# Row tiles of 64 for the carried states of a Mamba-2 and MoE layer, the output weights scaled in four groups, and a new order of the middle stage

## The chip, the cores and the metric

The program runs on the 8 cores of one Trainium2 chip; each core computes 512 of the 4096 tokens. The metric is the device time of the slowest core in microseconds, as the median of several executions. The engines are named as the profile does: PE is TensorE's matmul, PEld its weight load, DVE is VectorE, ACT is ScalarE, POOL is GpSimd, SP is SyncE, whose queue issues all DMAs here.

## The reference, cut to what matters

One layer: a layer norm, then a state-space mixer (Mamba-2) and a mixture of experts side by side on the normed tokens, both added to the input.

```python
zxbcdt = (xn @ W_in + b_in) * mup            # z: 2048, xBC: 2048 + 2*256, dt: 32
xBC = silu(conv4(xBC) + conv_b)              # causal depthwise convolution, 4 taps
dt = softplus(dt + dt_bias); a = exp(-dt * exp(A_log))
state[t] = a[t] * state[t-1] + dt[t] * x[t] B[t]       # 32 heads of 64, state size 32, 8 groups of 4 heads
y = state[t] . C[t] + D_param * x
y = groupnorm(y * silu(z)) * norm_w          # 8 groups
mix = y @ W_out + b_out
ffn = sigmoid(xn @ W_sgate) * shared(xn) + sum over the top 2 of 8 experts
out = x + mix + ffn
```

Shared and expert units are gated: `silu(gate) * up`, then a down projection. The width of the model is 256.

## The kernel before

**Stages.** Weights and tokens are loaded first. The *middle stage* (about 31 to 204 us) interleaves two things: the experts, in 17 blocks of 128 inner units, and the projections, convolutions and silus of the mixer. A core also runs the 512 tokens before its own (the "previous" tokens), since it needs their final state. The *scan* (about 204 to 289 us) walks the own tokens in four chunks `q` of 128 and eight groups `g` each, 32 steps `s = 8 q + g`. The *tail* projects the other half of the gate `z`, norms the groups and multiplies by the output weights.

**Precision.** Most weights are split into a high and a low f16 part, and a product is three matmuls (lines L610, L611, L612). The products of the scan and of the output weights are f32, which the profile shows as two records for each matmul written.

**Order.** Every engine has its own queue, strictly in the order in which its program issues, and semaphores join them. In the middle stage each engine walks one list, `MAIN` (L106), and does its own part of each item:
- `feed p`: two projections of previous tokens (PE) and their evacuations (ACT); `conv p`: their taps (DVE, L1552); `silu p`, `turn p`: the silu (ACT) and the transposes (PE, L698); `states p`: the products that sum the previous state (PE, L711); `ends p`: the last columns are kept (POOL).
- `own p`, `own conv p`, `own silu p`: the same for the own tokens. `state`: the previous state is taken (DVE).
- `experts n`: gate and up projections (PE), silu of the gate (ACT); `inner n`: gate times up (DVE, L1649, L1655); `hidden high n`, `hidden low n`: the split of the result (ACT L1116, POOL L1313); `down n`: the down projection (PE).
- `high (w, i)`, `low (w, i)`: piece `i` of a weight is split by one copy on ACT and one operation on DVE (L1452). `split`, `split low`: the same by two copies on ACT (L1023, L1025) and a subtraction on POOL. `gram`, `norms`, `spread`, `scale`, `largest`: the scale of a weight.
- `route`, `dt`, `tail`, `weigh b`: routing, step sizes, decays, and the B rows weighted by them (DVE, L1601). `after x`: POOL waits for x.

PSUM has eight banks: two accumulators, three in turn for ACT (`a_bank`) and three in turn for DVE (`d_bank`). `d_slot(item)` makes PE wait until DVE has taken the item that was in the bank before.

**The scan.** `diff(s)` builds decay differences (PE, L805, L806), `decays(s)` exponentiates them (ACT, L1194), `weigh(s)` multiplies them by the products of C and B (DVE, L1740). At each odd `s` PE does a pair of groups: `carried` adds what the state at the start of the chunk gives (L843), `within` what the chunk's own tokens give (L854), and `take_y` adds the result to `D * x` (DVE, L1751). `carried` multiplies by `sbd`, a block diagonal: rows are 4 heads of 32 state entries, columns 4 heads of 64, and 128 columns of two heads are used at a time with all 128 rows. Between the pairs stand `x_tokens` (PE, L815) with `steps_x` (DVE, L1660), `states` (PE, L830) with `new_states` (DVE, L1727, L1729), the products of C and B (PE, L797), the scale and split of the gate weights (`Z_GRAM_AT`, `Z_SCALE_AT`, `Z_SPLIT_AT`; DVE L1452), the gate projections (`Z_AT`), the halves of the residual (`TOTAL_AT`) and the scaling of the output weights by `norm_w` (`OUT_NORM_AT`; DVE L1809). All of these are set by step numbers at the top of the file.

## Time and profile before

| | |
|---|---|
| median of the runs | 340.26 us (339.83 to 340.31, 3 runs) |
| the profiled execution, its own time | 341.13 us |
| its span on the profiled core (core 1, the slowest) | 339.3 us |
| spans of the 8 cores | 334.1 to 339.3 us |
| busy over the span: PE, PEld, DVE, ACT, POOL | 302.3, 194.0, 255.7, 200.7, 102.8 us |
| the chain that ended last, by engine | PE 69%, DVE 15%, DMA 7%, issue 3%, ACT 3% |

The profile lists for each engine when it was busy, with which line, and what ended a wait. Matmuls are pipelined: a record's duration holds latency, so the cost of a matmul in a stream is read from the distance of the records, as the chain gives it, not from its own duration. "PEclk" is the granted clock of TensorE as a share of 2.4 GHz.

### The profile page before, as it was taken

How to read it: one execution, taken by the hardware profiler on the slowest of the kernel's cores; microseconds unless marked ns; L12 is line 12 of the kernel's file. 1: busy time of each engine (PE TensorE's matmuls, PEld its weight loads, DVE VectorE, ACT ScalarE, POOL GpSimd, SP SyncE). 2: the span in 40 equal slices, each digit the busy share in tenths (PEclk: the TensorE clock that was granted, in tenths of full speed). 3: DMA queues.
4: the chain of work that ended last, by engine and by line, in shares of the span. 5: the costliest groups of instructions: out<-in, count | busy, mean ns of one | idle time of the engine just before them, and what ended most of it. 6: DMA issues, size and time to landing. Idle time of an engine off the chain costs nothing.

```text
span 339.3 us, 6306 instructions; the slowest of 8 cores (334.1 to 339.3 us)
## 1 busy us (share of the span) xinstructions
PE 302.3 (89%) x2423; PEld 194.0 (57%) x2423; DVE 255.7 (75%) x479; ACT 200.7 (59%) x375; POOL 102.8 (30%) x109
## 2 busy tenths in 40 slices
PE   0748987489899999999999899997979999999996
PEld 0715744126455555444444459996957887456884
DVE  3069798987997677889998848879999554964443
ACT  1268073468989989785957355377562577961000
POOL 2130210232523464173314153235532130630300
PEclk9969897959999999989989999999997999998989
DMA  7998400000000000010000282138001010000001
GB/s 205 314 338 270 190 2 0 0 0 3 0 2 1 2 3 1 17 47 0 2 1 0 54 238 85 32 56 257 18 15 33 3 33 0 2 1 0 2 0 62
DMA packets 8157, 19.41 MB, mean 57 GB/s; under 512 B 1024, under 2 KB 5728, under 8 KB 7232
## 3 DMA queue, kind: packets, MB, share of 16 engines
q1 hardware_dynamic: 8128, 19.01, 18.2%
q8 instruction: 19, 0.31, 0.4%
q14 instruction: 10, 0.08, 0.1%
HBM read 17.96 MB, written 1.05 MB: 56 GB/s over the span
## 4 chain that ended last, share of the span: by engine, by line
PE 69%; DVE 15%; DMA 7%; issue 3%; ACT 3%; SPq 2%; POOL 1%; DVEq 0%; ACTq 0%; POOLq 0%
PE bank L610 11%; PE bank L611 10%; PE bank L612 10%; PE bank L994 9%; DMA xbc<-w_gu 7%; PE bank L854 4%; PE bank L843 4%; PE bank L660 3%; DVE late L1552 2%; PE bank L698 2%; PE bank L815 2%; PE bank L797 2%; DVE gu_l L1809 2%; PE bank L805 2%; PE bank L806 2%
## 5 line engine op out<-in xcount | busy, mean ns | idle before, releaser
L1552 DVE SCALAR_TENSOR_TENSOR arena<-arena,parm 128x512 f32<-128x512 f32 x45 | 34.8, 819 | 5.1 <-ACT arena L1053 4.3
L1052 ACT ACTIVATE arena<-bank,ev_bias,ev_scale 128x512 f32<-128x512 f32 x29 | 22.8, 786 | 21.8 <-PE bank L612 14.4
L610 PE MATMUL bank<-xh,gu_h 128*128 128x512 f16 (+1 forms) x68 | 27.5, 405 | 5.1 <-DVE arena L1649 5.0
L1194 ACT ACTIVATE late<-bank,da 128x128 f32<-128x128 f32 x64 | 17.6, 379 | 23.1 <-PE bank L806 23.1
L1552 DVE SCALAR_TENSOR_TENSOR late<-arena,parm,late 128x512 f32<-128x512 f32 x42 | 30.2, 767 | 1.0 <-ACT late L1053 1.0
L994 PE MATMUL bank<-gu_l,xbc 128*128 128x256 f32 x128 | 30.8, 404 | 0.0
L994 PEld LDWEIGHTS bank<-gu_l,xbc 128*128 128x128 f32 x128 | 25.8, 203 | 4.9 <-issue 0.8
L611 PE MATMUL bank<-xl,gu_h 128*128 128x512 f16 (+1 forms) x68 | 27.7, 407 | 0.0
L612 PE MATMUL bank<-xh,gu_l 128*128 128x512 f16 (+1 forms) x68 | 27.7, 407 | 0.0
L1751 DVE SCALAR_TENSOR_TENSOR xbc<-xbc,parm,bank 128x128 f32<-128x128 f32 x64 | 19.2, 341 | 9.9 <-PE bank L854 9.4
L1782 DVE SCALAR_TENSOR_TENSOR wd_l<-bank,gv,wd_l 128x256 f32<-128x256 f32 x32 | 14.0, 480 | 16.2 <-PE bank L994 15.4
L1313 POOL TENSOR_TENSOR arena<-arena 128x512 f16<-128x512 f32 (+1 forms) x9 | 12.3, 1374 | 34.4 <-ACT arena L1116 25.6
L843 PE MATMUL bank<-arena 128*128 128x128 f32 x128 | 19.0, 291 | 3.5 <-DVE arena L1660 2.4
L610 PE MATMUL bank<-late,wx_h 128*128 128x512 f16 (+1 forms) x40 | 16.6, 423 | 5.6 <-DVE wx_l L1452 4.9
L1322 POOL TENSOR_TENSOR arena<-sc,cf 128x1024 f32<-128x1024 f32 x8 | 15.1, 1893 | 20.3 <-DVE sc L1729 15.6
L1552 DVE SCALAR_TENSOR_TENSOR late<-late,parm 128x512 f32<-128x512 f32 x27 | 21.1, 780 | 0.0
L1194 ACT ACTIVATE arena<-bank,da 128x128 f32<-128x128 f32 x64 | 17.7, 385 | 4.1 <-PE bank L806 4.1
L660 PE MATMUL bank<-xbc 128*128 128x128 bf16 (+1 forms) x110 | 10.1, 250 | 11.1 <-DMA xbc<-w_x 9.8
L1649 DVE SCALAR_TENSOR_TENSOR arena<-bank,in_scale,arena 128x512 f32<-128x512 f32 (+1 forms) x17 | 12.7, 745 | 9.4 <-PE bank L612 6.4
L843 PEld LDWEIGHTS bank<-arena 128*128 128x128 f32 x128 | 16.6, 197 | 5.1 <-DVE arena L1660 2.9
L1053 ACT ACTIVATE late<-bank,late 128x512 f32<-128x512 f32 x23 | 18.2, 790 | 0.0
L1137 ACT ACTIVATE arena<-bank,down_s 128x512 f32<-128x512 f32 (+1 forms) x17 | 11.8, 692 | 9.0 <-PE bank L612 8.9
(259 smaller groups left out, 802.1 us busy)
## 6 DMA issues: line engine op xcount, KB each, us to landing
xbc<-w_x SPq DMA_DIRECT2D x4, 640.0 KB, 9.8
xbc<-w_down SPq DMA_DIRECT2D x1, 2176.0 KB, 8.8
arena<-c_rows SPq DMA_DIRECT2D x32, 64.0 KB, 2.4
gu_h<-w_z SPq DMA_DIRECT2D x1, 2048.0 KB, 11.2
gu_l<-w_out SPq DMA_DIRECT2D x1, 2048.0 KB, 11.8
xbc<-w_gu SPq DMA_DIRECT2D x1, 1152.0 KB, 23.1
arena<-x SPq DMA_DIRECT2D x2, 512.0 KB, 8.0
xbc<-w_gu SPq DMA_DIRECT2D x1, 1024.0 KB, 14.3
```

The source lines that it names most:

```text
L610: mm(o, wh, rh, start=start, stop=False)
L611: mm(o, wh, rl, start=False, stop=False)
L612: return mm(o, wl, rh, start=False, stop=stop)
L660: last = mm(b[0:m, 0:m], w, w, start=i == 0 and k == 0, stop=i == PIECES[j] - 1 and k + P >= width, skip_group_check=True)
L843: mm(b[:, span(pr)], sbd[:, g, pr * P:(pr + 1) * P], crep[:, g, :], start=pr == 0, stop=False, skip_group_check=True)
L994: last = mm(b[:, j * D:(j + 1) * D], xbc[:, n, span(2 * k + j)], wo[:, n, :], start=n == 2 * g, stop=n == 2 * g + 1)
L1052: fn(u[n % RU][:, TAPS - 1:UW], b[:, :], ACT.Identity, bias=ev_bias[:, j:j + 1], scale=ev_scale[:, j:j + 1])
L1053: ins = fn(acc[n % RACC], b[:, :], ACT.Identity, bias=tap_bias[:, k:k + 1], scale=tap_scale[:, k:k + 1])
L1194: ins = fn(lb[s % 4][:, span(h)], b[:, span(h)], ACT.Exp, bias=da_own[:, q, 4 * g + h:4 * g + h + 1])
L1322: gp.tensor_tensor(sbd[:, 4 * b:4 * b + 4, :].rearrange("p g (h w) -> p g h w", h=4), sc[:, 4 * b:4 * b + 4, :].unsqueeze(2).broadcast_to( ...
L1552: ins = v.scalar_tensor_tensor(a, uu[:, j:j + TT], w, a, ALU.mult, ALU.add)
L1751: ins = v.scalar_tensor_tensor(xx, xx, d_par[:, 2 * g + k:2 * g + k + 1], b[:, span(k)], ALU.mult, ALU.add)
```

## The change

- **Row tiles.** `carried` takes both groups of a pair. For each group it multiplies rows 0 to 63 of `sbd` (two heads) into one bank and rows 64 to 127 (the other two heads) into another. A bank therefore holds the same half of the heads for both groups of the pair. `within`, `take_y`, `gate_y` and the wait in `weigh` follow the new layout; `within` signals its two banks one after the other.
- **Output weights.** The sixteen scalings by `norm_w` are done in four groups of four, after steps 17, 19, 21 and 23, not all after step 15; the output products wait for four signals.
- **Step numbers of the scan.** The gram of the gate weights moves from 5 to 3, the first half of the residual from 5 to 3, the second from 21 to 31, the splits on ACT from 8, 9, 11, 13 to 7, 11, 13, 14 (on DVE from 9, 11, 13, 15 to 9, 13, 15, 15), the gate projections 2 to 4 earlier by one or two steps, the gates of the first half from 31 to 29.
- **Order of the middle stage.** `MAIN` is a new permutation of the same work, with one difference: the last piece of the gate and up weights, (WGU, 3), is split by `high` and `low` and no longer by `split` and `split low`.

```diff
--- before.py
+++ after.py
@@ -67,15 +67,15 @@
 DOWN_LAG = 4
 
 
-Z_GRAM_AT, Z_SCALE_AT, Z_SPLIT_AT = 5, 7, (8, 9, 11, 13)
+Z_GRAM_AT, Z_SCALE_AT, Z_SPLIT_AT = 3, 7, (7, 11, 13, 14)
 STATES_AT, X_AT = 3, {3: [0, 1], 5: [2], 7: [3]}
-OUT_NORM_AT = 15
-TOTAL_AT = {5: 0, 21: 1}
+OUT_NORM_AT = 17
+TOTAL_AT = {3: 0, 31: 1}
 
 
 Z_AHEAD = NX // 2
-Z_AT = {18: 0, 19: 1, 21: 2, 22: 3, 26: 4, 27: 5, 28: 6, 29: 7}
-GATES_AT = 31
+Z_AT = {18: 0, 19: 1, 20: 2, 21: 3, 24: 4, 27: 5, 28: 6, 29: 7}
+GATES_AT = 29
 
 WX, WGU, WDOWN, WZ = range(4)
 PIECES = {WX: CHUNKS, WGU: 4, WDOWN: 4, WZ: 4}
@@ -104,41 +104,40 @@
 
 
 MAIN = [
-    ("after", ("conv", 1)), ("ends", 0), ("feed", 0), ("conv", 0), ("feed", 1), ("tokens", 1), ("gram", WGU),
-    ("norms", WGU), ("spread", WGU), ("conv", 1), ("scale", WGU), ("small", 0), ("take small", 0), ("high", (WGU, 0)),
-    ("feed", 2), ("exp", 0), ("low", (WGU, 0)), ("gram", WDOWN), ("experts", 0), ("norms", WDOWN), ("route", 0),
-    ("inner", 0), ("dt", 0), ("conv", 2), ("largest", WGU), ("tokens low", 1), ("ends", 1), ("experts", 1),
-    ("silu", 0), ("inner", 1), ("high", (WGU, 1)), ("hidden high", 0), ("silu", 1), ("high", (WGU, 2)),
-    ("spread", WDOWN), ("scale", WDOWN), ("turn", 0), ("feed", 3), ("hidden high", 1), ("experts", 2), ("feed", 4),
-    ("low", (WGU, 2)), ("low", (WGU, 1)), ("hidden low", 0), ("ends", 2), ("largest", WDOWN), ("hidden low", 1),
-    ("ends", 3), ("inner", 2), ("turn", 1), ("split", (WDOWN, 0)), ("conv", 3), ("tail", 0), ("take tail", 0),
-    ("two banks", 0), ("experts", 3), ("inner", 3), ("tail decay", 0), ("split low", (WDOWN, 0)),
-    ("split low", (WDOWN, 1)), ("ends", 4), ("hidden low", 2), ("ends", 5), ("after", ("inner", 4)),
-    ("hidden low", 3), ("weigh b", 0), ("split", (WDOWN, 1)), ("hidden high", 2), ("high", (WDOWN, 2)), ("feed", 5),
-    ("silu", 2), ("experts", 4), ("conv", 4), ("inner", 4), ("states", 1), ("down", 0), ("down", 1),
-    ("hidden high", 3), ("turn", 2), ("hidden high", 4), ("conv", 5), ("experts", 5), ("silu", 3), ("inner", 5),
-    ("states", 2), ("turn", 3), ("feed", 6), ("hidden high", 5), ("down", 2), ("high", (WDOWN, 3)), ("feed", 7),
...
+    ("ends", 0), ("feed", 0), ("conv", 0), ("feed", 1), ("tokens", 1), ("gram", WGU), ("norms", WGU), ("spread", WGU),
+    ("conv", 1), ("scale", WGU), ("small", 0), ("take small", 0), ("high", (WGU, 0)), ("low", (WGU, 0)),
+    ("gram", WDOWN), ("exp", 0), ("experts", 0), ("norms", WDOWN), ("route", 0), ("inner", 0), ("dt", 0),
+    ("after", ("conv", 1)), ("largest", WGU), ("tokens low", 1), ("ends", 1), ("hidden low", 0), ("ends", 2),
+    ("turn", 0), ("silu", 0), ("silu", 1), ("hidden high", 0), ("high", (WGU, 1)), ("experts", 1), ("inner", 1),
+    ("spread", WDOWN), ("feed", 2), ("feed", 3), ("high", (WGU, 2)), ("scale", WDOWN), ("hidden high", 1),
+    ("experts", 2), ("silu", 2), ("conv", 2), ("inner", 2), ("tail", 0), ("turn", 1), ("take tail", 0),
+    ("low", (WGU, 1)), ("low", (WGU, 2)), ("largest", WDOWN), ("hidden low", 1), ("ends", 3), ("after", ("conv", 3)),
+    ("hidden low", 2), ("after", ("conv", 0)), ("ends", 4), ("conv", 3), ("feed", 4), ("tail decay", 0),
+    ("hidden high", 2), ("experts", 3), ("inner", 3), ("hidden low", 3), ("split low", (WDOWN, 0)),
+    ("after", ("inner", 4)), ("hidden low", 4), ("ends", 5), ("weigh b", 0), ("split", (WDOWN, 0)), ("experts", 4),
+    ("silu", 3), ("hidden high", 3), ("split", (WDOWN, 1)), ("inner", 4), ("feed", 5), ("two banks", 0), ("turn", 2),
+    ("conv", 4), ("states", 1), ("down", 0), ("experts", 5), ("high", (WDOWN, 2)), ("inner", 5), ("feed", 6),
+    ("silu", 4), ("silu", 5), ("high", (WDOWN, 3)), ("hidden high", 4), ("turn", 3), ("down", 1), ("states", 2),
+    ("down", 2), ("conv", 5), ("low", (WDOWN, 3)), ("low", (WDOWN, 2)), ("conv", 6), ("experts", 6), ("inner", 6),
+    ("high", (WGU, 3)), ("states", 3), ("turn", 4), ("hidden high", 5), ("hidden low", 5), ("after", ("conv", 5)),
...
+    ("hidden low", 14), ("inner", 16), ("hidden low", 15), ("hidden high", 15), ("experts", 16),
 ]
 
 
@@ -835,25 +834,30 @@
             def carried(s):
 
                 q, g = divmod(s, G)
-                b = d_slot(("y", s))
+                banks = [d_slot(("y", s)), d_slot(("y", s + 1))]
                 if g % 4 == 0:
                     pe.wait_ge(s_cs.sem, s_cs.at((q, g // 4)))
                     pe.wait_ge(s_sbd.sem, s_sbd.at((q - 1, g // 4)))
+                for k in range(2):
+                    for pr in range(2):
+                        rows = slice(2 * S * pr, 2 * S * (pr + 1))
+                        mm(banks[pr][:, span(k)], sbd[rows, g + k, pr * P:(pr + 1) * P], crep[rows, g + k, :], start=k == 0,
+                           stop=False, skip_group_check=True)
+
+            def within(s):
+
+                g = s % G
                 for pr in range(2):
-                    mm(b[:, span(pr)], sbd[:, g, pr * P:(pr + 1) * P], crep[:, g, :], start=pr == 0, stop=False,
-                       skip_group_check=True)
-
-            def within(s):
-
-                g = s % G
-                b = d_bank[d_bank_of[("y", s)]]
-                pe.wait_ge(s_m.sem, s_m.at(s))
-                for pr in range(2):
-                    for e in range(2):
-                        h = 2 * pr + e
-                        last = mm(b[HP * e:HP * (e + 1), span(pr)], xd[:, (4 * g + h) * HP:(4 * g + h + 1) * HP],
-                                  mb[s % 4][:, span(h)], start=False, stop=True, skip_group_check=True)
-                last.then_inc(d_full.sem, 1)
+                    b = d_bank[d_bank_of[("y", s + pr)]]
+                    for k in range(2):
+                        if pr == 0:
+                            pe.wait_ge(s_m.sem, s_m.at(s + k))
+                        for e in range(2):
+                            h = 2 * pr + e
+                            last = mm(b[HP * e:HP * (e + 1), span(k)],
+                                      xd[:, (4 * (g + k) + h) * HP:(4 * (g + k) + h + 1) * HP],
+                                      mb[(s + k) % 4][:, span(h)], start=False, stop=True, skip_group_check=True)
+                    last.then_inc(d_full.sem, 1)
 
             def turn_result(k):
 
@@ -937,9 +941,7 @@
                 if s % 2 == 0:
                     continue
                 carried(s - 1)
-                carried(s)
                 within(s - 1)
-                within(s)
                 if s == 1:
                     b_tokens(0)
                 if s == Z_GRAM_AT:
@@ -1001,7 +1003,7 @@
                 if n == Z_AHEAD + 7:
                     turn_sums(0)
                 gate_input(n)
-            pe.wait_ge(s_normed, 1)
+            pe.wait_ge(s_normed, 4)
             for g in range(G):
                 for k in range(2):
                     times_w_out(g, k)
@@ -1735,7 +1737,7 @@
                 dve.wait_ge(a_done.sem, a_done.at(("diff", s)))
                 dve.wait_ge(s_g.sem, s_g.at((q, g // 4)))
                 if s >= 4:
-                    dve.wait_ge(d_full.sem, d_full.at(("y", s - 4)))
+                    dve.wait_ge(d_full.sem, d_full.at(("y", (s - 4) | 1)))
                 k = g % 4
                 v.tensor_tensor(mb[s % 4].rearrange("p (h i) -> p h i", h=4),
                                 lb[s % 4].rearrange("p (h i) -> p h i", h=4),
@@ -1744,11 +1746,12 @@
 
             def take_y(s):
 
-                q, g = divmod(s, G)
+                q, pr = s // G, s % 2
                 b = taken(("y", s))
                 for k in range(2):
-                    xx = xbc[:, 2 * g + k, span(q)]
-                    ins = v.scalar_tensor_tensor(xx, xx, d_par[:, 2 * g + k:2 * g + k + 1], b[:, span(k)],
+                    n = 2 * (s % G - pr + k) + pr
+                    xx = xbc[:, n, span(q)]
+                    ins = v.scalar_tensor_tensor(xx, xx, d_par[:, n:n + 1], b[:, span(k)],
                                                  ALU.mult, ALU.add)
                 ins.then_inc(d_done.sem, 1)
 
@@ -1756,7 +1759,7 @@
 
                 for n in blocks:
                     dve.wait_ge(s_gate.sem, s_gate.at(n)) if n < Z_AHEAD else dve.wait_ge(a_done.sem, a_done.at(("z", n)))
-                    dve.wait_ge(d_done.sem, d_done.at(("y", G * (Q - 1) + n // 2)))
+                    dve.wait_ge(d_done.sem, d_done.at(("y", G * (Q - 1) + n // 4 * 2 + n % 2)))
                     v.tensor_tensor(xbc[:, n, :], xbc[:, n, :], sz[n], ALU.mult).then_inc(s_y.sem, 1)
 
             def group_squares(k):
@@ -1803,9 +1806,10 @@
                 for i, at in enumerate(Z_SPLIT_AT):
                     if s == (at + 1) // 2 * 2 + 1:
                         split_low(WZ, i, s_lo_z)
-                if s == OUT_NORM_AT:
+                if 0 <= s - OUT_NORM_AT < NX // 2:
                     dve.wait_ge(s_raw_out, 16)
-                    for n in range(NX):
+                    o = (s - OUT_NORM_AT) // 2 * 4
+                    for n in range(o, o + 4):
                         ins = v.tensor_scalar(wo[:, n, :], wo[:, n, :], norm_w[:, n:n + 1], None, ALU.mult)
                     ins.then_inc(s_normed, 1)
                 if s in TOTAL_AT:
```

## Rows read from the trace of the kernel before

**Rows 1.** Busy time by stage: from:to, length, busy PE, PEld, DVE, ACT, POOL, PEclk, DMA share, GB/s

```profile
31.70:92.00 60.30, 50.07 (x331) 28.34 (x332) 53.27 (x106) 35.08 (x46) 15.70 (x21) 0.86 0.10 38
92.00:140.00 48.00, 47.44 (x427) 25.21 (x424) 37.97 (x54) 42.92 (x70) 17.91 (x20) 0.99 0.01 2
140.00:190.00 50.00, 49.00 (x246) 21.98 (x244) 45.64 (x67) 37.47 (x61) 17.37 (x22) 0.93 0.03 11
...
204.50:289.10 84.60, 79.70 (x1029) 67.84 (x1029) 67.03 (x144) 49.44 (x143) 27.60 (x20) 0.98 0.19 51
289.10:339.30 50.20, 46.83 (x218) 32.45 (x216) 28.24 (x55) 14.41 (x25) 12.06 (x6) 0.92 0.03 11
```

**Rows 2.** The same columns, the scan's second half in two stretches

```profile
232.00:256.00 24.00, 19.10 (x203) 15.59 (x196) 23.76 (x48) 13.29 (x38) 10.78 (x8) 0.98 0.22 69
256.00:289.10 33.10, 33.10 (x389) 26.80 (x390) 20.18 (x48) 19.68 (x53) 6.32 (x4) 0.96 0.07 18
```

**Rows 3.** Timeline of PE and DVE and chain, 236 to 259: start, length, line

```profile
236.71 1.31 PE L843 MATMUL bank<-arena 128*128 128x128 f32 x8 [0.93 <-DVE sc L1729]
254.62 0.95 PE L843 MATMUL bank<-arena 128*128 128x128 f32 x4 [2.38 <-DVE arena L1660]
247.04 6.93 DVE L1809 TENSOR_SCALAR gu_l<-gu_l,parm 128x256 f32<-128x256 f32 x16
256.96 1.72 PE bank L854 x16
```

**Rows 4.** The chain: start, length, line, number of records

```profile
204.49 0.95 PE bank L843 x8
205.44 1.02 PE bank L854 x16
210.91 1.03 PE bank L830 x64
36.50 3.50 PE bank L647 x32
```

**Rows 5.** The chain where the last expert block begins

```profile
200.53 0.22 PE bank L612
200.75 0.32 PE bank L610
```

**Rows 6.** DMA issues of SP (start), and issues by size with us to landing

```profile
194.48 0.43 SPq L581 DMA_DIRECT2D gu_h<-w_z  x1
202.18 0.35 SPq L583 DMA_DIRECT2D wd_l<-x  x1
...
gu_h<-w_z SPq DMA_DIRECT2D x1, 2048.0 KB, 11.2
wd_l<-x SPq DMA_DIRECT2D x1, 512.0 KB, 4.8
```

**Rows 7.** Timeline of ACT and DVE around the splits of the gate and up weights

```profile
110.68 2.28 ACT L1023 ACTIVATE xbc<-xbc,up_s 128x2304 f32<-128x2304 f32 x1
112.99 2.12 ACT L1025 ACTIVATE gu_h<-xbc 128x2304 f16<-128x2304 f32 x1
120.00 4.07 DVE L1552 SCALAR_TENSOR_TENSOR arena<-arena,parm 128x512 f32<-128x512 f32 x6 [4.28 <-ACT arena L1053]
70.67 2.35 DVE L1452 SCALAR_TENSOR_TENSOR gu_l<-wd_l,up_s,gu_h 128x2048 f16<-128x2048 f32 x1
```

**Rows 8.** Timeline of PE and DVE, 63 to 90; a window of PE with its clock

```profile
68.05 0.61 PE L610 MATMUL bank<-xh,gu_h 128*128 128x512 f16 x1 [5.03 <-DVE arena L1649]
89.77 0.65 PE L711 MATMUL bank<-out_t,arena 128*32 128x64 f32 x32 [1.14 <-DVE arena L1601]
...
68.00:77.00 9.00, 8.25 (x19) 0.50 0.00 0
...
63.27 4.06 DVE L1552 SCALAR_TENSOR_TENSOR late<-arena,parm,late 128x512 f32<-128x512 f32 x6
83.06 0.75 DVE L1649 SCALAR_TENSOR_TENSOR arena<-bank,in_scale,arena 128x512 f32<-128x512 f32 x1 [2.02 <-PE bank L612]
```

More of the change, by code:

```diff
@@ L127 @@
-    ("inner", 8), ("turn", 7), ("hidden high", 7), ("inner", 9), ("own conv", 1), ("state", 0), ("silu", 8),
-    ("experts", 9), ("hidden high", 8), ("own silu", 0), ("turn", 8), ("states", 7), ("down", 5), ("own", 2),
-    ("own conv", 2), ("hidden low", 7), ("states", 8), ("down", 6), ("own silu", 1), ("hidden high", 9),
-    ("hidden low", 8), ("after", ("inner", 8)), ("own", 3), ("experts", 10), ("inner", 10), ("own silu", 2),
-    ("own", 4), ("three banks", 0), ("hidden low", 9), ("own conv", 3), ("inner", 11), ("own conv", 4),
@@ new lines @@
+    ("after", ("conv", 4)), ("split low", (WDOWN, 1)), ("ends", 6), ("after", ("inner", 5)), ("hidden low", 6),
+    ("ends", 7), ("ends", 8), ("feed", 7), ("turn", 5), ("silu", 6), ("states", 4), ("down", 3), ("hidden high", 6),
+    ("experts", 7), ("conv", 7), ("inner", 7), ("states", 5), ("turn", 6), ("feed", 8), ("silu", 7), ("down", 4),
+    ("experts", 8), ("hidden high", 7), ("conv", 8), ("inner", 8), ("low", (WGU, 3)), ("hidden low", 7), ("turn", 7),
+    ("states", 6), ("own", 0), ("own conv", 0), ("hidden low", 8), ("hidden high", 8), ("own", 1), ("experts", 9),
@@ new lines @@
+    ("silu", 8), ("own conv", 1), ("inner", 9), ("own conv", 2), ("own conv", 3), ("state", 0), ("down", 5),
+    ("states", 7), ("turn", 8), ("own", 2), ("own silu", 0), ("after", ("inner", 6)), ("own", 3), ("hidden high", 9),
+    ("experts", 10), ("own", 4), ("own silu", 1), ("states", 8), ("down", 6), ("inner", 10), ("own", 5), ("down", 7),
+    ("own conv", 4), ("inner", 11), ("own silu", 2), ("own silu", 3), ("hidden high", 10), ("hidden low", 9),
+    ("three banks", 0), ("own conv", 5), ("experts", 11), ("after", ("own conv", 4)), ("experts", 12),
@@ L142 @@
+    ("own silu", 8), ("hidden high", 13), ("hidden low", 13), ("inner", 14), ("down", 11), ("own conv", 9),
+    ("down", 12), ("hidden high", 14), ("experts", 15), ("inner", 15), ("cum", 0), ("take cum", 0), ("own silu", 9),
+    ("hidden low", 14), ("inner", 16), ("hidden low", 15), ("hidden high", 15), ("experts", 16),
 ]
```

21 lines of the change are left out of this document (5 added, 16 removed).

## The prediction, before the result was known

> **What bounds the kernel now.** I read first the table of busy time by stage [rows 1]. In the prefix of the middle stage (31.7 to 92 us) TensorE works 50.1 of 60.3 us at a mean granted clock of 0.86. From 92 to 140 and from 140 to 190 it works 47.4 of 48.0 and 49.0 of 50.0: it is the bound there. In the scan (204.5 to 289.1) it works 79.7 of 84.6, in the tail 46.8 of 50.2.
>
> Then I split the scan [rows 2]. From 232 to 256 TensorE works 19.1 of 24.0 while VectorE works 23.8 of 24.0: here VectorE sets the pace. All of the scan's 4.9 us of idle TensorE lies in this stretch; in the other 60.6 us TensorE never rests. From 256 to the end VectorE works only 20.2 of 33.1.
>
> The waits say what VectorE was late with [rows 3]. The carried products at 236.71 waited for the new state (L1729). Those at 254.62 waited 2.38 us for `steps_x` (L1660), which stands in VectorE's queue behind sixteen scalings of the output weights: one block of 6.93 us from 247.04. What follows the wait runs slowly too: the within products at 256.96 take 1.72 us where they take 1.02 elsewhere [rows 3, 4].
>
> **Row tiles (carried, within, take_y).** The carried products of a pair of groups are 8 records, 0.95 us; the within products are 16 records, 1.02 us [rows 4]. The count stays 8: the old product contracts 128 rows of a block diagonal of which half is zero, the new one contracts the 64 rows that are not, and two neighbours use different halves of the array and different banks. The trace has no such row tile, so I bound its price:
> - Lower end: half of the within products' 1.02 us, 0.51 us. They have the same moving width (128 columns, f32) and alternate two column halves of the array in the same order, at 64 ns a record against 119 for the carried.
> - Upper end of the products: the weights may remain the limit. The small products move only 41 columns against 128 columns of f32 weights and still cost 3.50/32 = 109 ns each [rows 4]. Eight such loads are 0.87 us.
> - A change of tile height: where the last expert block goes from 128 to 64 rows, its first matmul takes 0.32 us instead of 0.22 [rows 5]. I add 0.10 for each pair.
>
> I take 0.51 + 0.10 = 0.61 us, a gain of 0.34, because the state products with four column tiles of 32 need 1.03/64 = 16 ns a record [rows 4], less than a quarter of 109 (27 ns): loads into different parts of the array do overlap, at least by columns. If the loads do not overlap by rows, the price is 0.97, a loss of 0.02; nothing lower than 0.51 + 0 seems open, a gain of 0.44, and 0.95 + 0.10, a loss of 0.10, is the other end. The gain counts where TensorE is the bound: 12 of the 16 pairs lie outside 232 to 256. 12 x 0.34 = **4.1 us** (range -1.2 to 5.3).
>
> The Trainium skill, "TensorE: Matmul & The Clock Gate", section "LDWEIGHTS (loading the stationary operand)", says that a load's time goes by its columns, and that 32 rows take as long as 128. The small products agree with 109 ns for 128 columns; by that rule alone the carried products would stay near 0.87 us and the edit would be worth nothing, the first rival below.
>
> Both banks of a pair are now claimed before the first carried product, and the first of them is full only when both weighted decays are there. Neither is late: a bank's earlier user is the pair before, and VectorE's queue has both `weigh` ahead of the `take_y` that it feeds. Cost nothing; if it were not covered, half the carried products, 0.3 us a pair. `take_y` keeps its two operations.
>
> **Output weights in four groups.** The block of 6.93 us after pair 15 goes; 1.73 us stand after each of pairs 17, 19, 21 and 23. What TensorE loses to it now: its wait begins at 254.62 - 2.38 = 252.24 and the within products end at 258.68, which is 6.44 us for 0.95 + 1.02 of work, so **4.5 us** are lost. The groups fall where VectorE has room: 20.2 + 6.9 = 27.1 of 33.1 us [rows 2], and the first two stand under two gate products each. Gain 4.5; if the groups make VectorE late again at 19, 21 and 23, only the bare wait of 2.4 is gained.
>
> **The rest of the scan.** The gram of the gate weights at 3 instead of 5 needs them in memory: issued at 194.48, landed 11.2 later, 205.7, before the second pair (208.9). The first half of the residual at 3 needs x: 202.18 + 4.8 = 207.0 [rows 6]. Both move TensorE work from one saturated pair to another: nothing. The second half goes from 21 to 31, again within saturated TensorE time: nothing. `GATES_AT` 29 instead of 31 changes no order, since ScalarE has nothing at 30 and 31: nothing. The splits keep their number in VectorE's bound stretch (9, 13, 15, 15 for 9, 11, 13, 15): nothing. But ScalarE now waits for the scale of the gate weights at 7, ahead of the decays of group 10: a copy of 1024 elements, by the copy of 2304 in 2.12 us [rows 7] some 0.94, of which VectorE hides half behind its own work. I charge **0.5 us** (0 to 1).
>
> **The middle stage.** What decides lies before 92 us. In the present order VectorE runs the step sizes, then `conv 2` (4.06 us), then `inner 1`, and TensorE stands 5.03 us until it [rows 8]; after that its clock is at 0.50, the lower level, for 9 us. The new order puts `inner 1` and the scale of the down weights ahead of `conv 2`, and gives TensorE `feed 2` and `feed 3` behind `experts 1`, so that the wait ends 4 us sooner and is filled with other work. But that gain does not survive whole: VectorE has the same work up to the weighted B rows, for which TensorE waits at 89.77, and its only long idle time on the way is 2.02 us at 81 to 83 [rows 8]. So **2.0 us** is what can reach 92. There the new order asks the same products of a saturated TensorE, so I carry the 2.0 to the end. Most it could be: the 5.03 + 1.14 us of waits shown, and some of the slow clock, 7 us. Least: one new wait as long as the 5.03, a loss of 5.
>
> The last gate/up piece goes from ScalarE and GpSimd (two copies, 2.28 + 2.12 us, and a subtraction there) to one copy and one operation on VectorE, 2.35 x 2304/2048 = 2.64 us [rows 7]. In the present order VectorE stands 4.28 us behind exactly those copies; that covers the 2.64. Cost nothing with that cover, 2.64 without.
>
> **Sum.** 4.1 + 4.5 - 0.5 + 2.0 = 10.1 us less. Against the profiled execution's 341.1 us that is 331.0; it lies 0.9 above the median of the runs, 340.3, from which I get **330.2 us**.
>
> **Rivals.**
> - *The weight loads stay the bound of the carried products* (0.97 for 0.95). For it: 109 ns at 41 columns. Against it: 16 ns with four column tiles. The 4.1 us go: 334.3.
> - *The groups of output weights stall the pairs again.* For it: each group stands ahead of the new state and of `steps_x` in VectorE's queue. Against it: 6 us of room. 2.1 us less gain: 332.3.
> - *The middle stage gains nothing*, since TensorE runs into VectorE a block later (`experts 4` waits for `inner 3`). Gain 8.1: 332.2; with a new wait of 2 us, 334.2.
> - *Slower: VectorE becomes the bound of the middle's second half.* From 140 to 190 it works 45.6 of 50 us [rows 1], and the new order gives it 2.64 us more. A pair's taps cost 4.06 us. When the own tokens' taps run two pairs later against TensorE than now, 8.1 us, the scan's gain is gone; from there it is slower, and three pairs, 12.2 us, give 340.3 - 8.1 + 12.2 = 344.4. Against it: VectorE idles 10 us between 92 and 140.
> - *No change*: the middle's loss just eats the scan's gain: 340.
>
> **How the numbers follow.** Forecast as summed 0.45 (its own range 328 to 332). Weight loads 0.20; groups stall 0.10; middle gains nothing 0.12; slower 0.09; no change 0.04. A difference under 0.2%, 0.7 us, cannot be told from none. Faster by more: 0.87; within: 0.04; slower: 0.09. For the range: the slower cases and no change are 0.13 above it; it reaches over the first three rivals (334.3) with the bounds of the middle, up to 336.5, and down to 325.5 for a middle stage that gains most of its 7.
>
> **What would show it.** Right: carried records of a pair in about 0.6 us of the chain, 64 rows high; no TensorE wait for L1660 near pair 19, and the scan in about 76.5 us instead of 84.6; four short groups of L1809; the first state product near 87.6. Wrong: carried records still near 0.95 us; TensorE idle behind L1809 or L1727 at pairs 21 or 23; or a scan that begins later than 204.5, which would put the error in the middle stage.

## The result and the profile after

| | before | after |
|---|---|---|
| median of four runs | 340.28 us | 331.12 us |
| profiled execution, own time | 341.13 us | 331.13 us |
| its span on the profiled core | 339.3 us (core 1) | 329.3 us (core 5) |
| first carried product, median of 8 cores | 204.2 us | 202.1 us |
| scan, first carried to last within, median of 8 cores | 84.5 us | 76.6 us |

The medians differ by 9.2 us, where 10.1 were forecast; the ratio is 0.9749 (95%: 0.971 to 0.9787). The scan starts 2.1 us sooner and is 7.9 us shorter. On four cores of before the tail after the scan runs at a lower granted clock (0.92 to 0.95, on the others 0.99 and 1.00), so tails are not compared. Times here and below are medians of the executions outside the chip's slower state, in which the cores of a die show a lower clock.

In the profile after, line numbers are shifted by one to four: carried L844, within L857, `take_y` L1754, `steps_x` L1662, the scaling of the output weights L1813.

The windows of the kernel after answer to [rows 1, 2]. Columns: from:to, length, busy time of PE, PEld, DVE, ACT, POOL with their counts, PEclk, DMA share, GB/s.

```profile
31.60:92.00 60.40, 50.71 (x342) 30.39 (x343) 54.91 (x110) 38.94 (x53) 12.80 (x17) 0.86 0.11 39
92.00:140.00 48.00, 47.76 (x426) 25.12 (x425) 44.41 (x53) 38.98 (x62) 18.94 (x22) 1.00 0.01 2
140.00:188.00 48.00, 44.88 (x241) 21.18 (x240) 46.71 (x68) 37.03 (x61) 15.77 (x20) 0.98 0.03 12
203.70:281.90 78.20, 74.27 (x1025) 60.41 (x1024) 65.31 (x143) 49.02 (x142) 27.76 (x20) 0.98 0.20 53
...
222.00:247.00 25.00, 21.43 (x311) 18.36 (x309) 22.11 (x44) 15.90 (x46) 12.21 (x8) 0.93 0.46 117
247.00:281.90 34.90, 34.54 (x428) 25.67 (x425) 27.60 (x68) 23.62 (x63) 9.80 (x7) 1.00 0.06 17
```

TensorE's weight loads in the scan fall from 67.8 to 60.4 us. Of its idle time in the scan 3.9 us remain, nearly all before 247; this core's scan takes 78.1 us, that of the seven others 76.5 to 76.7. After 247 it rests 0.4 us although VectorE now has 27.6 us of work there: the groups found room.

The chain of the kernel after, in the scan, answers to [rows 4]. Columns: start, length, line, records.

```profile
251.69 0.65 PE bank L844 x8
252.33 1.02 PE bank L857 x16
```

A carried pair takes 0.65 us (0.95 before), a within pair still 1.02.

VectorE's timeline of the kernel after shows the four groups that replace the block of [rows 3]: start, length, line.

```profile
250.19 1.92 DVE L1813 TENSOR_SCALAR gu_l<-gu_l,parm 128x256 f32<-128x256 f32 x4
...
254.60 1.13 DVE L1813 TENSOR_SCALAR gu_l<-gu_l,parm 128x256 f32<-128x256 f32 x4
...
261.85 2.14 DVE L1813 TENSOR_SCALAR gu_l<-gu_l,parm 128x256 f32<-128x256 f32 x4
...
266.75 1.23 DVE L1813 TENSOR_SCALAR gu_l<-gu_l,parm 128x256 f32<-128x256 f32 x4
```

TensorE's waits between 31 and 92 us of the kernel after, longest first, answer to [rows 8]. Columns: line, what it waited for, total us, times, longest.

```profile
PE bank L697 <- ACT arena L1055: 2.7, 1, 2.7
PE bank L609 <- ACT out_t L1080: 2.2, 1, 2.2
PE bank L609 <- DVE gu_l L1454: 1.9, 1, 1.9
PE bank L762 <- DVE arena L1651: 1.2, 1, 1.2
```

The wait of 5.03 us (5.0 to 6.8 on the eight cores of before) is gone and its time reappears as several waits that end on ScalarE, a weight split and an `inner`. The 2.2 us for ScalarE stand on all eight cores of after. The longest wait differs: on six cores it is 2.9 us for `inner 3` (L1651), and only on two, this one among them, is it one for ScalarE (2.7 and 3.1 us).

### The profile page after: what moved, and what is told of

Same layout as the page of the kernel before. It is cut to its first block, busy times and chain, and to the rows that moved or that the text cites. A ratio compares the mean times of both kernels' runs of the same rounds, so it can differ in the third digit from the quotient of the medians.

```text
span 329.3 us, 6318 instructions; the slowest of 8 cores (325.0 to 329.3 us)
## 1 busy us (share of the span) xinstructions
PE 291.3 (88%) x2423; PEld 185.9 (56%) x2423; DVE 261.7 (79%) x480; ACT 199.5 (61%) x374; POOL 102.3 (31%) x108
## 4 chain that ended last, share of the span: by engine, by line
PE 47%; DVE 28%; issue 7%; DMA 7%; ACT 6%; SPq 2%; POOL 1%; DVEq 0%; ACTq 0%; POOLq 0%
DVE late L1554 11%; PE bank L996 8%; DMA xbc<-w_gu 7%; PE bank L609 6%; PE bank L610 6%; PE bank L611 6%; DVE arena L1554 5%; PE bank L857 4%; PE bank L844 3%; PE bank L814 2%; DVE arena L1651 2%; PE bank L659 2%; PE bank L796 2%; PE bank L804 2%; PE bank L805 2%
## 5 line engine op out<-in xcount | busy, mean ns | idle before, releaser
L1554 DVE SCALAR_TENSOR_TENSOR late<-arena,parm,late 128x512 f32<-128x512 f32 x42 | 34.8, 876 | 0.0
L609 PE MATMUL bank<-xh,gu_h 128*128 128x512 f16 (+1 forms) x68 | 28.3, 416 | 2.0 <-DVE gu_l L1454 1.9
L996 PE MATMUL bank<-gu_l,xbc 128*128 128x256 f32 x128 | 28.2, 380 | 0.0
L996 PEld LDWEIGHTS bank<-gu_l,xbc 128*128 128x128 f32 x128 | 24.2, 190 | 4.1 <-DVE wd_l L1785 0.8
L1754 DVE SCALAR_TENSOR_TENSOR xbc<-xbc,parm,bank 128x128 f32<-128x128 f32 x64 | 19.1, 339 | 6.3 <-PE bank L857 6.3
L659 PE MATMUL bank<-xbc 128*128 128x128 bf16 (+1 forms) x110 | 11.3, 268 | 12.4 <-DMA xbc<-w_x 10.6
L609 PE MATMUL bank<-late,wx_h 128*128 128x512 f16 (+1 forms) x40 | 15.0, 381 | 7.1 <-DVE wx_l L1454 4.9
L804 PE MATMUL bank<-cb 128*128 128x128 bf16 x128 | 17.7, 224 | 0.9 <-ACT late L1196 0.9
L1315 POOL TENSOR_TENSOR late<-arena,late 128x512 f16<-128x512 f32 x8 | 10.5, 1311 | 23.5 <-ACT late L1118 11.8
L805 PE MATMUL bank<-cumb,cb 96*128 96x128 bf16 x128 | 17.8, 224 | 0.0
L1375 POOL TENSOR_TENSOR arena<-arena 128x512 f32<-128x512 f32 x8 | 10.8, 1356 | 21.2 <-ACT arena L1184 18.1
## 6 DMA issues: line engine op xcount, KB each, us to landing
xbc<-w_x SPq DMA_DIRECT2D x4, 640.0 KB, 10.7
```

Of the source, the lines that this page charges most:

```text
L609: mm(o, wh, rh, start=start, stop=False)
L804: mm(b[:, span(h)], identb, maskneg, start=True, stop=False, skip_group_check=True)
L805: last = mm(b[:, span(h)], sel[H][:, 4 * g + h:4 * g + h + 1].broadcast_to([96, P]), cumb[:, span(q)], start=False, stop=True, skip_group_ ...
L996: last = mm(b[:, j * D:(j + 1) * D], xbc[:, n, span(2 * k + j)], wo[:, n, :], start=n == 2 * g, stop=n == 2 * g + 1)
L1315: gp.tensor_tensor(hl[f % DOWN_LAG][0:m, :], hin[f % 2][0:m, :], hh[f % DOWN_LAG][0:m, :], ALU.subtract).then_inc(s_hl.sem, 1)
L1554: ins = v.scalar_tensor_tensor(a, uu[:, j:j + TT], w, a, ALU.mult, ALU.add)
```

## The experiments

Each ran in five rounds beside the kernel before on its chip (medians of before 338.99, 339.31 and 338.98 us in the three batches). "Scan" is the median over the 8 cores of the profiled execution. Where the text gives a difference in time without its source, it is the ratio's share of 339 us.

| kernel | what it is | us | ratio (95%) | scan |
|---|---|---|---|---|
| tiles_only | before + row tiles | 339.03 | 0.9988 (0.9961 to 1.0016) | 83.6 |
| groups_only | before + four groups | 333.80 | 0.9848 (0.9814 to 0.9882) | 79.6 |
| order_only | before + new `MAIN` | 337.64 | 0.9958 (0.9936 to 0.9981) | 84.4 |
| steps_only | before + new step numbers | 340.19 | 1.0043 (1.0017 to 1.0069) | 85.4 |
| no_tiles | after, row tiles undone | 332.29 | 0.9794 (0.9773 to 0.9816) | 79.3 |
| claim_early | before, both banks claimed first | 342.00 | 1.0092 (1.0062 to 1.0123) | 86.9 |
| halves_in_turn | after, one half's products first | 330.30 | 0.9731 (0.971 to 0.9753) | 76.6 |
| splits_by_need | after, two splits moved late | 329.44 | 0.9705 (0.9682 to 0.9728) | 75.2 |
| same_half | after, all on rows 0 to 63 | 335.19 | 0.9894 (0.9869 to 0.9919) | 82.1 |
| old_order | after, `MAIN` undone | 331.21 | 0.9772 (0.9749 to 0.9795) | 76.5 |
| no_groups | after, one block | 336.89 | 0.9926 (0.9897 to 0.9954) | 83.6 |
| splits_later | splits_by_need, first two later too | 328.25 | 0.9676 (0.9653 to 0.9698) | 74.0 |

Where in the scan the time goes is read from the distance between the starts of the carried products of successive pairs (us, median over the 8 cores, from TensorE's timelines; a pair is named by its odd step; six of the fifteen distances):

| pair to pair | 9, 11 | 11, 13 | 15, 17 | 17, 19 | 19, 21 | 21, 23 |
|---|---|---|---|---|---|---|
| before | 4.18 | 7.38 | 3.52 | 9.31 | 8.34 | 6.34 |
| tiles_only | 4.49 | 7.62 | 3.31 | 10.29 | 8.51 | 6.09 |
| groups_only | 4.18 | 7.37 | 3.52 | 6.77 | 6.20 | 6.34 |
| steps_only | 5.12 | 6.16 | 3.52 | 10.66 | 9.85 | 4.61 |
| claim_early | 4.58 | 7.61 | 3.59 | 10.43 | 7.82 | 6.34 |
| no_groups | 5.12 | 6.62 | 3.86 | 11.00 | 9.58 | 4.36 |
| no_tiles | 5.11 | 6.16 | 3.52 | 7.19 | 7.49 | 4.61 |
| after | 5.12 | 6.62 | 3.87 | 6.47 | 7.24 | 4.36 |
| splits_later | 4.49 | 5.22 | 3.31 | 6.47 | 7.24 | 4.36 |

**Row tiles alone.** `carried`, `within`, `take_y`, `gate_y` and the wait in `weigh` of after, all else of before:

```diff
-                b = d_slot(("y", s))
+                banks = [d_slot(("y", s)), d_slot(("y", s + 1))]
...
+                        mm(banks[pr][:, span(k)], sbd[rows, g + k, pr * P:(pr + 1) * P], crep[rows, g + k, :], start=k == 0,
...
```

> The kernel before with the row tiles alone. By the sum of the prediction, at the 0.65 us a pair that the changed kernel shows (0.30 less): 12 pairs in which TensorE is the bound, 3.6 us, so 336.7. Rival (the gain is swallowed, since VectorE sets the pace at pairs 11 to 19 and the pairs before only run into that stretch): only the six pairs after 19 count, 1.8 us, 338.5.

No gain in time that can be measured, which neither the sum nor its rival expected, although the records are as cheap as in after; the scan is 0.9 us shorter. The distance to pair 19 grows by 0.98 us. TensorE's timeline of tiles_only, core 6, at pair 19 (start, length, line, form, in brackets the idle time before it and what ended it):

```profile
254.86 1.23 PE L845 MATMUL bank<-arena 64*128 64x128 f32 x8 [3.76 <-DVE xbc L1755]
256.02 1.97 PE L858 MATMUL bank<-late,arena 128*64 128x128 f32 x16
```

The window there (PEclk is the third figure from the end):

```profile
254.00:258.00 4.00, 3.14 (x28) 2.62 (x32) 3.24 (x10) 0.00 (x0) 0.00 (x0) 0.50 0.02 4
```

The same place of the kernel before, core 6:

```profile
254.03 0.71 PE L843 MATMUL bank<-arena 128*128 128x128 f32 x4 [2.38 <-DVE arena L1660]
255.15 0.71 PE L843 MATMUL bank<-arena 128*128 128x128 f32 x4 [0.40 <-DVE xbc L1751]
255.79 1.09 PE L854 MATMUL bank<-late,arena 128*64 128x128 f32 x16
```

Before, the first half of the carried products starts when its own bank is free. With both banks claimed, TensorE idles in one piece until a `take_y` behind the block, 3.76 us, and then runs at 0.50, the lower level of 1.2 GHz. In tiles_only all 8 cores show a mean clock under 0.85 between 256 and 260 us. The clock does not tell the two kernels apart, though: core 6 is one of three cores of before on which it stays up there, and over all cores the distance from pair 19 to 21 is 8.34 us in before and 8.51 in tiles_only.

**Claiming both banks, without the tiles.** This tests that reading by itself:

```diff
                 b = d_slot(("y", s))
+                if s % 2 == 0:
+                    d_slot(("y", s + 1))
```

> The kernel before, except that TensorE claims both banks of a pair ahead of its first carried product; products and layout are the old ones. Theory (in the kernel with tiles alone the first carried product of pair 19 waited until both banks were free, and the longer idle time brought the lower clock): TensorE stands 3.7 us instead of 2.4 before pair 19, its clock goes to 0.5 behind it, and the time is 2 to 3 us above the kernel before. Rival (the tiles themselves run slowly there, or the lower clock was chance): within 0.7 us of the kernel before.

Slower by 0.92%, 3.1 us, about as expected, and by 2.4 of scan. TensorE's timeline, core 6:

```profile
214.00 1.13 PE L845 MATMUL bank<-arena 128*128 128x128 f32 x8 [0.38 <-DVE arena L1662]
...
229.55 1.13 PE L845 MATMUL bank<-arena 128*128 128x128 f32 x8 [0.24 <-DVE xbc L1753]
...
242.66 1.13 PE L845 MATMUL bank<-arena 128*128 128x128 f32 x8 [0.36 <-DVE arena L1662]
...
256.68 1.60 PE L845 MATMUL bank<-arena 128*128 128x128 f32 x8 [3.49 <-DVE xbc L1753]
258.22 1.98 PE L856 MATMUL bank<-late,arena 128*64 128x128 f32 x16
```

The early claim costs 1.1 us at pair 19 and 0.2 to 0.5 in the distances to pairs 5, 11, 13, 15 and 31. The clock falls behind pair 19, as expected, but the next distance, 7.82, is not longer than the 8.34 of before, so the lower clock is no part of the price that these medians show. Pairs 5, 11 and 15 are the first rows above, which are not waits in before: the second bank is late there, and in two of them its user was not the pair before but `x_tokens`, whose bank `steps_x` (L1662) empties. tiles_only claims early too, and its scan is 3.3 us shorter than that of claim_early: the cheaper products give back what the claim takes, and 0.9 more.

**Output weights alone, and everything without them.**

```diff
-                if s == OUT_NORM_AT:
+                if 0 <= s - OUT_NORM_AT < NX // 2:
                     dve.wait_ge(s_raw_out, 16)
-                    for n in range(NX):
+                    o = (s - OUT_NORM_AT) // 2 * 4
+                    for n in range(o, o + 4):
```

> The kernel before with the output weights in four groups alone. By the sum of the prediction: 4.5 us less, 335.8, with no wait for L1660 before pair 19. Rival (the groups stall the pairs at 19, 21 and 23 again): 2.4 us less, 337.9, with TensorE waits for L1727, L1729 or L1660 in these pairs.

no_groups is after with the old loop at step 15 and one signal:

```diff
-OUT_NORM_AT = 17
+OUT_NORM_AT = 15
```

> The changed kernel with the sixteen scalings of the output weights in one block after step 15 again. Theory (tiles and groups interact: with both banks claimed at once the block makes TensorE stand longer and brings the lower clock): 7 to 8 us slower than the changed kernel, 338.5, not the 5.2 us that the groups gained alone; TensorE idle nearly 4 us before pair 19 and a clock near 0.5 behind it. Rival (the two add up): 5 us slower, 336.

Alone the groups give 5.2 us of time, 4.9 of scan. Taken out of after they cost 6.0 us of time (0.9926 beside 0.9749), between the 7 to 8 expected and the rival's 5, and 7.0 of scan (76.6 to 83.6). Two things make this difference of 2.1 in the scan. The larger is the new step numbers: with them and without the tiles the groups are worth 6.1 (85.4 in steps_only, 79.3 in no_tiles, whose `MAIN` leaves the scan alone, see below). Two splits of the gate weights now stand ahead of the block, not one, and TensorE waits 3.3 us at pair 19 and not 2.4. VectorE's timeline of steps_only, core 6:

```profile
246.33 2.47 DVE L1452 SCALAR_TENSOR_TENSOR late<-gu_h,up_s,late 128x1024 f16<-128x1024 f32 x2
248.72 6.94 DVE L1809 TENSOR_SCALAR gu_l<-gu_l,parm 128x256 f32<-128x256 f32 x16
```

The other 0.9 comes with the tiles and their claim of both banks. TensorE's timeline of no_groups, core 6:

```profile
253.15 1.23 PE L844 MATMUL bank<-arena 64*128 64x128 f32 x8 [4.47 <-DVE xbc L1754]
254.30 1.97 PE L857 MATMUL bank<-late,arena 128*64 128x128 f32 x16
```

In after and in groups_only no wait stands at pair 19. Their timelines, core 6, groups_only and then after:

```profile
252.49 1.05 PE L843 MATMUL bank<-arena 128*128 128x128 f32 x8
```

```profile
248.35 0.71 PE L844 MATMUL bank<-arena 64*128 64x128 f32 x8
```

So the block was the trouble, and both the new step numbers and the early claim made it worse. The tiles are worth 0.9 us of scan in the kernel before, 1.8 with the new step numbers (steps_only to no_groups), and 2.7 with the block gone as well.

**The middle stage alone, and everything without it.** The two lists swapped; one line of each:

```diff
-    ("after", ("conv", 1)), ("ends", 0), ("feed", 0), ("conv", 0), ("feed", 1), ("tokens", 1), ("gram", WGU),
+    ("ends", 0), ("feed", 0), ("conv", 0), ("feed", 1), ("tokens", 1), ("gram", WGU), ("norms", WGU), ("spread", WGU),
```

> The kernel before with the new order of the middle stage alone. By the sum of the prediction: 2.0 us less, 338.3, the first state product some 1 us and the scan some 2 us earlier, and the scan's length unchanged. Rival (the shorter middle stage of the changed kernel is chance between executions or comes from the slow clock): within 0.7 us of the kernel before.

> The changed kernel with the old order of the middle stage. Theory: the order alone gave 1.4 us and its effect lies before the scan, so this is 1.4 to 2 us slower than the changed kernel, 332.8, with the same scan of 76.6 us. Rival (order and scan interact as tiles and groups do): 4 us or more, or nothing.

order_only is 1.4 us faster. old_order was expected to be 1.4 to 2 us slower than after; its ratio of 0.9772 beside 0.9749 is 0.8 us and lies within the intervals, so undoing the order doesn't show in the time. The cores' own starts of the scan scatter by up to 3 us within one execution (200.9 to 203.7 in after), and the slowest sets the time. Over more profiles it shows: the median start of the scan averages 202.1 us in eight kernels with the new list (after, order_only, no_tiles, halves_in_turn, splits_by_need, same_half, no_groups, splits_later) and 203.8 in six with the old one. I take 1.4 to 1.7 us.

**The step numbers alone, and everything without the tiles.**

```diff
-Z_GRAM_AT, Z_SCALE_AT, Z_SPLIT_AT = 5, 7, (8, 9, 11, 13)
+Z_GRAM_AT, Z_SCALE_AT, Z_SPLIT_AT = 3, 7, (7, 11, 13, 14)
```

> The kernel before with the step numbers alone (gram and first half of the residual at 3, second half at 31, splits, gate projections, gates). By the sum of the prediction: 0.5 us more from ScalarE's wait at step 7, 340.8. Rival (the earlier gate projections and the split moved away from pair 11 shorten the stretch in which VectorE sets the pace): 1 us less, 339.3.

> The changed kernel without the row tiles (old carried, within and take_y). Theory: alone the tiles gained nothing only because they lengthened the wait behind the one block of output weights; without that block they are worth 0.3 us in each pair where TensorE is the bound, so this is some 3 us slower than the changed kernel, 334, its scan 79.5 instead of 76.6. Rival: the tiles are worth nothing in the changed kernel either, 331.

In the old kernel the new numbers cost 1.5 us, where 0.5 was expected, and 0.9 of scan: the second split ahead of the block is shown above. With the groups they gain 0.3 (79.6 in groups_only, 79.3 in no_tiles; `MAIN` leaves the scan alone, 84.5 and 84.4). no_tiles is 2.7 us longer in the scan than after: that is what the tiles are worth. In time it is 2.0 us behind halves_in_turn, which ran in its batch and has the scan of after (see below). By the distances on core 6 the tiles save 1.15 us from pair 1 to 9 (four times 0.29), 1.33 from 19 to 29 (five times 0.27), 0.44 from pair 31 to the last within product, and nothing from 9 to 19 (0.12 longer) and from 29 to 31 (0.09 longer). The windows of that stretch, core 6, after and then no_tiles:

```profile
226.00:245.00 19.00, 16.42 (x263) 14.25 (x261) 18.23 (x33) 13.05 (x38) 10.08 (x7) 1.00 0.37 100
```

```profile
226.00:245.00 19.00, 17.93 (x262) 16.09 (x263) 18.29 (x34) 13.17 (x38) 10.04 (x7) 1.00 0.29 94
```

VectorE has the same 18.2 and 18.3 of 19.0 us; TensorE's 1.5 us less becomes idle time. Its timeline in after, core 6, shows where it stands:

```profile
233.00 0.71 PE L844 MATMUL bank<-arena 64*128 64x128 f32 x8 [0.39 <-DVE arena L1662]
...
238.01 0.71 PE L844 MATMUL bank<-arena 64*128 64x128 f32 x8 [0.36 <-DVE arena L1662]
...
241.88 0.71 PE L844 MATMUL bank<-arena 64*128 64x128 f32 x8 [0.62 <-DVE xbc L1754]
```

**Why a row tile is cheaper.** In the first kernel the four products of a pair run half by half and no longer alternate; in the second all use rows 0 to 63 of the weights and of C.

```diff
-                for k in range(2):
-                    for pr in range(2):
+                for pr in range(2):
+                    for k in range(2):
```

> The changed kernel with the carried products of a pair in another order: both groups of rows 0 to 63 first, then both of rows 64 to 127. Same products, same banks. If the gain comes from neighbours that use different halves of the array at once, only one of the four matmuls has such a neighbour beside it: 0.65 us a pair becomes about 0.85 to 0.95, and the time is 2 to 3 us above the changed kernel, 333.5. Rival (64 rows load or run faster by themselves): still 0.65 us, 331.

```diff
-                        rows = slice(2 * S * pr, 2 * S * (pr + 1))
+                        rows = slice(0, 2 * S)
```

> The changed kernel with all carried products of a pair on rows 0 to 63 (the heads of rows 64 to 127 get the wrong rows, so the output differs; the number, shape and banks of the products are the same). If the gain needs both halves of the array at work at once, nothing overlaps here: 0.65 us a pair becomes about 0.95 to 1.05, the scan about 3 us longer, 334. Rival (a product of 64 rows is cheaper by itself, for example because its weights load faster): still 0.65 us, 331.

The chain of halves_in_turn, a carried pair:

```profile
253.81 0.65 PE bank L844 x8
```

The chain of same_half:

```profile
203.42 1.09 PE bank L844 x8
204.50 1.02 PE bank L857 x16
```

halves_in_turn missed its expectation: I took alternation between neighbours to be what makes loads overlap, and 0.65 us stays 0.65 with four records in a row on one half. same_half settles the rest: 1.09 us for 8 records of 64 rows is more than the 0.95 of the full height, and its scan is 5.5 us longer, where some 3 were expected. So 64 rows are no cheaper by themselves; all of the gain is that the two halves work side by side, whatever their order.

The starts of the single records in the traces (medians of the pairs at full clock) say the same. From the second record on, one follows the other by 112 ns in before and in same_half alike; the 0.14 us that same_half has over before lie at the beginning of the pair, where the height of the products changes. In after and in halves_in_turn the records start in twos, 7 and 13 ns apart, and one two follows the other by 112 ns. In halves_in_turn products of the second half thus start beside those of the first, although they stand behind them in the program. This is read from the distances; a record does not name its half.

**Gate-weight splits.** Only two of the four pieces are needed for the gates projected during the scan. Both kernels below do the other two late, on ScalarE at steps 24 and 26, on VectorE at 25 and 27, with a wait for them ahead of the second half of the gates; the second also moves the first two behind pair 11.

```diff
-Z_GRAM_AT, Z_SCALE_AT, Z_SPLIT_AT = 3, 7, (7, 11, 13, 14)
+Z_GRAM_AT, Z_SCALE_AT, Z_SPLIT_AT = 3, 7, (8, 11, 24, 26)
+Z_PIECE = (0, 2, 1, 3)
...
-                        pe.wait_ge(s_lo_z, PIECES[WZ])
+                        pe.wait_ge(s_lo_z, 2)
```

> The changed kernel, with the four pieces of the gate weights split when they are needed: the first gates' two pieces at steps 8 and 11 on ScalarE (9 and 13 on VectorE), the two of the second half's gates at 24 and 26 (25 and 27). ScalarE's wait for the scale moves behind the decays of group 10. Theory (VectorE sets the pace from pair 7 to 17 and has room after pair 21): two splits of 1.3 us and the wait of 0.5 us leave that stretch, some 3 us less than the changed kernel, 328. Rival (TensorE's own work bounds this stretch as soon as VectorE is relieved, or ScalarE does): under 1 us.

```diff
-Z_GRAM_AT, Z_SCALE_AT, Z_SPLIT_AT = 3, 7, (8, 11, 24, 26)
+Z_GRAM_AT, Z_SCALE_AT, Z_SPLIT_AT = 3, 7, (11, 13, 24, 26)
```

> As the kernel that splits the gate weights when they are needed, with the first two pieces at 11 and 13 on ScalarE (13 and 15 on VectorE) and not at 8 and 11. Theory (VectorE is behind from pair 7 on and the wait shows first at pair 13, where new state and two step products must come first): one split less ahead of pair 13 takes 1 us more away, 328. Rival (what is taken before pair 13 is waited for at pairs 15 and 17): within 0.5 us of that kernel, 329.5.

The first takes 1.4 us off the scan, half of the 3 that were expected, the second 2.6. ScalarE's wait for the scale shows in the kernel after as TensorE's waits for the decays (timeline):

```profile
226.52 0.23 PE L804 MATMUL bank<-cb 128*128 128x128 bf16 x1 [0.51 <-ACT late L1196]
...
227.55 0.23 PE L804 MATMUL bank<-cb 128*128 128x128 bf16 x1 [0.40 <-ACT late L1196]
```

Without it the distance from pair 9 to 11 is 4.49 us in splits_by_need where it was 5.12. With the first pieces later as well, 11 to 13 falls from 6.42 in splits_by_need (6.62 in after) to 5.22. Compare the windows of core 6, about from pair 7 to pair 17, after and then splits_later:

```profile
217.70:242.00 24.30, 20.82 (x315) 17.79 (x316) 21.85 (x47) 16.68 (x50) 12.42 (x9) 1.00 0.44 117
```

```profile
219.00:240.00 21.00, 19.64 (x306) 17.14 (x304) 19.28 (x43) 14.01 (x44) 10.39 (x9) 1.00 0.37 128
```

Idle TensorE shrinks from 3.5 to 1.4 us; the second window ends 1.2 us ahead of pair 17, and up to there, over the same 315 records, it is 1.4 as well. splits_later is the fastest kernel of all, 10.7 us under before in its batch (338.98 to 328.25).

## Why the prediction was right, and where it was not

The time, 331.1 us, lies 0.9 from the forecast, and the scan takes 76.6 us where 76.5 was written. That agreement is partly luck, a cancelling of errors. The measured terms follow one path from before to after, by groups_only and no_tiles; the parts interact, so another path divides the same sum differently.

| term | predicted | measured in the scan or its start |
|---|---|---|
| row tiles | 4.1 | 2.7 (79.3 - 76.6) |
| output weights | 4.5 | 4.9 (84.5 - 79.6) |
| step numbers | -0.5 | 0.3 (79.6 - 79.3) |
| middle stage | 2.0 | 1.4 to 1.7 |
| sum | 10.1 | 9.3 to 9.6; the time 9.2 |

- **Row tiles, 4.1 us.** The mis-sized term. The price of a pair was close (0.61, measured 0.65; the change of tile height in it, put at 0.10, is 0.14 by same_half beside before). The pairs at which it counts were not 12: the five distances from 9 to 19, which VectorE sets, and the one from 29 to 31, at which TensorE waits 0.36 us for a bank, give back 0.2 together. Nine distances at 0.28 and the 0.44 behind pair 31 make 2.9, less 0.2: 2.7.
- **The reason behind 0.61.** Half right. Products of different row halves overlap (0.65 against 1.09 in same_half). That neighbours must differ was wrong (halves_in_turn). The first rival's rule is one of the Trainium skill: "TensorE: Matmul & The Clock Gate", section "LDWEIGHTS (loading the stationary operand)", says that fewer rows load no faster. The trace agrees for one half by itself: 112 ns from record to record at 64 rows, as at 128. The Trainium skill, "TensorE: Matmul & The Clock Gate", section "The mechanism", says that loads overlap running matmuls only when the row groups differ. For row halves the trace agrees, 0.65 us on two beside 1.09 on one; the state products, four column tiles over the same rows at 16 ns a record [rows 4], overlap too, so the "only" does not hold for columns here.
- **"Both banks claimed: cost nothing".** The step that failed. I held that a bank's earlier user is the pair before; it can be `x_tokens`, and at pair 19 of the kernel before the `steps_x` and the `take_y` that empty the two banks stand behind the block. claim_early prices it at 3.1 us of time and 2.4 of scan, and it is why tiles_only gains nothing in time. The forecast of the whole held because the groups remove the block. The bound that I gave for it, 0.3 us a pair, is near what the five other pairs lose (0.2 to 0.5), not what pair 19 does (1.1).
- **Output weights, 4.5 us.** Right in place and nearly in size: no wait near pair 19 in after, 4.9 us. But the sixteen scalings are not the cause by themselves. Of the block's 6.93 us 2.65 are waiting for GpSimd (last section), and on the one core of before where that is absent TensorE does not wait ahead of pair 19: the distance from 17 to 19 is 6.77 us, as in groups_only, and the scan of 80.5 already has 4.0 of the 4.9. Whether moving GpSimd's work does as well as the groups was not tried. The rival that the groups stall again didn't come: TensorE rests 0.4 of 34.9 us in that stretch.
- **ScalarE's wait at step 7, 0.5 us.** Right in kind: 0.63 by splits_by_need, 0.9 without the tiles (4.18 to 5.11 from groups_only to no_tiles). But the other step numbers, costed at nothing, give back more: together +0.3, with the groups in place; without them -0.9, as two splits then delay the block.
- **Middle stage, 2.0 us.** Right that the wait of 5.03 ends and that little of it reaches the scan; 1.4 to 1.7. The forecast of the first state product, 87.6 us, was too early: 88.7 (89.7 before; over all profiles 88.2 with the new list and 89.3 with the old). New waits stand ahead of it: 2.2 us for ScalarE, which I had not looked at, and on six cores 2.9 us for `inner 3`, which is what the third rival named. VectorE did not become the bound of the middle's second half: it works 46.7 of 48.0 us there, and TensorE, with 44.9, stands once, 3.1 us ahead of `x_tokens` (L814); in before it stands 1.2 us there on four cores and 3.8 on the other four, in two waits, there and shortly ahead.

## What to carry to other kernels

Price each part alone and in company: here one part was worth 0.9 us of scan, and nothing in time, in the old kernel and 2.7 of scan with the other parts in place, in part because it waits for more at once and so lengthens the stall that another part removes. A product that contracts a block diagonal can be cut into row tiles; what gained here is that two halves are in flight together, and the same height on one half lost. Work that only the next stage needs belongs out of the stretch where its engine sets the pace, even if it was put there to be early.

## What was not expected of the hardware

**One stall, two prices.** TensorE waits the same 2.38 us at pair 19 in seven of the eight cores of the kernel before. In two of the seven the granted clock stays at 1.00 afterwards and the next pair follows after 7.2 us; in five it falls, and on core 4, where it falls at once, the distance is 9.4. TensorE's timeline on core 4, beside core 6 above:

```profile
252.68 2.33 PE L843 MATMUL bank<-arena 128*128 128x128 f32 x8 [2.38 <-DVE arena L1660]
254.94 1.98 PE L854 MATMUL bank<-late,arena 128*64 128x128 f32 x16
```

After the single waits of 3.7 us in tiles_only the clock fell on all eight, and the next pair follows after 7.5 us on three cores and 8.5 on five.

**VectorE's block waits for GpSimd.** On core 2 of the kernel before the stall is absent: the sixteen scalings take 4.28 us there and not 6.93, and the scan 80.5 us and not 84.5. Durations of the one line (minimum, median, maximum in ns), core 2 and then core 6, each with GpSimd's timeline at that time:

```profile
L1809 DVE TENSOR_SCALAR gu_l<-gu_l,parm x16: 340/341/342, 246.3 to 250.3; 128x256 f32<-128x256 f32 x16
...
247.95 3.78 POOL L1373 TENSOR_TENSOR arena<-arena 128x512 f32<-128x512 f32 x1 [2.63 <-DMA arena<-c_rows]
```

```profile
L1809 DVE TENSOR_SCALAR gu_l<-gu_l,parm x16: 340/342/1352, 246.4 to 253.0; 128x256 f32<-128x256 f32 x16
...
247.96 1.27 POOL L1373 TENSOR_TENSOR arena<-arena 128x512 f32<-128x512 f32 x1 [2.52 <-ACT arena L1182]
```

Either GpSimd's operation lasts 3.78 us, to beyond the end of the block, or a scaling lasts 1352 ns and GpSimd's 1.27. One of the two stands still. On the seven other cores three scalings are long (1352, 1197 and 1125 ns on core 6, the rest about 341), beside three operations of GpSimd (1.27, 1.04 and 1.09 us). The Trainium skill, "SBUF — State Buffer", section "Who interferes with whom", says that a VectorE operation in a mode that uses two ports and a GpSimd operation exclude each other for a whole instruction, and that the one that issues first goes on. The trace agrees in both directions; that the scalings run in such a mode no run shows by itself. So the block that I priced at 6.93 us holds 2.65 us of such waiting (6.93 - 4.28). Where it is absent the wait of 2.38 us at pair 19 is absent too. The groups in after, 1.92, 1.13, 2.14 and 1.23 us, hold some of it still: 6.42 together, 1.9 more than four times the 1.13 of the second.
